# Another fixed order of the steps and other PSUM banks in a four-layer cross-attention kernel

**Profiler page.** The page is one execution under the profiler, slowest core; times in us unless marked ns, Lnnn a source line. Parts: engine busy times, 40 slices in busy tenths (PEclk is TensorE's granted clock), DMA queues, the critical chain, the costliest instruction groups (busy, mean ns, idle before and its releaser), DMA issues.

```text
span 1197.6 us, 35319 instructions
## 1 busy us (share of the span) xinstructions
PE 1178.5 (98%) x13184; PEld 974.1 (81%) x13184; DVE 942.7 (79%) x2298; ACT 849.1 (71%) x2277; POOL 608.6 (51%) x1003
## 2 busy tenths in 40 slices
PE   9999999999999999999999999999999999999998
PEld 8778788787887878788788887878888787888877
DVE  4787887978788697787978788697887879779764
ACT  4777687767867778686767877677786786866543
POOL 3554664646455463654646455473654645363341
PEclk8999999999999999999999999999999999999999
DMA  8401000100100000010000100000000100000000
GB/s 238 142 33 31 2 24 1 31 2 16 33 6 27 5 14 19 11 30 5 24 1 2 44 6 23 8 15 2 22 28 2 31 13 6 8 6 2 1 7 10
DMA packets 27623, 27.91 MB, mean 23 GB/s; under 512 B 11072, under 2 KB 25408, under 8 KB 26816
## 3 DMA queue, kind: packets, MB, share of 16 engines
q1 hardware_dynamic: 26240, 24.99, 6.9%
q10 hardware_dynamic: 1216, 0.66, 0.3%
HBM read 23.53 MB, written 2.10 MB: 21 GB/s over the span
## 4 chain that ended last, share of the span: by engine, by line
PE 88%; DVE 4%; issue 3%; POOL 2%; ACT 2%; DMA 1%; SPq 0%; POOLq 0%; DVEq 0%; ACTq 0%
PE bank L659 10%; PE bank L539 9%; PE bank L932 9%; PE attended L614 9%; PE bank L942 9%; PE bank L599 9%; PE bank L694 6%; PE bank L665 5%; PE bank L720 4%; PE bank L683 4%; PE bank L707 4%; PE bank L652 3%; PE bank L510 2%; PE bank L433 2%; PE bank L711 2%
## 5 line engine op out<-in xcount | busy, mean ns | idle before, releaser
L586 POOL TENSOR_SCALAR p_a<-p_a,rec_a 128x256 f32<-128x256 f32 x512 | 245.9, 498 | 93.2 <-DVE rec_a L560 92.7
L575 ACT ACTIVATE p_a<-bank,nmax_a 128x256 f32<-128x256 f32 x512 | 237.6, 475 | 67.9 <-DVE nmax_a L554 66.8
L554 DVE TENSOR_REDUCE nmax_a<-bank 128x2 f32<-128x512 f32 x256 | 170.5, 680 | 24.0 <-PE bank L539 23.0
L599 PE MATMUL bank<-ident,p_a 128*128 128x128 f32 x1024 | 142.2, 274 | 0.3
L539 PE MATMUL bank<-cc,q_a 64*128 64x256 f32 x1024 | 133.4, 391 | 1.1 <-issue 0.2
L599 PEld LDWEIGHTS bank<-ident,p_a 128*128 128x128 f32 x1024 | 117.0, 141 | 13.2 <-issue 8.0
L614 PE MATMUL attended<-p_a,v_a 128*64 128x256 f32 x1024 | 125.2, 386 | 0.0
L539 PEld LDWEIGHTS bank<-cc,q_a 64*128 64x128 f32 x1024 | 94.7, 186 | 29.1 <-issue 15.2
L575 ACT ACTIVATION_READ_ACCUMULATOR p_a<-bank,nmax_a 128x1 f32 x512 | 104.9, 205 | 0.0
L614 PEld LDWEIGHTS attended<-p_a,v_a 128*64 128x64 f32 x1024 | 67.4, 136 | 41.5 <-issue 11.3
L632 DVE COPY p_a<-bank 128x512 f32<-128x512 f32 x128 | 86.3, 679 | 6.2 <-PE bank L599 5.5
(11 more groups left out here) (265 smaller groups left out, 2855.4 us busy)
## 6 DMA issues: line engine op xcount, KB each, us to landing
xx<-in_x SPq DMA_DIRECT2D x32, 128.0 KB, 3.0
cc<-in_ctx SPq DMA_DIRECT2D x32, 128.0 KB, 2.9
wc<-in_wc SPq DMA_DIRECT2D x3, 1024.0 KB, 7.3
k_c<-in_ctx SPq DMA_DIRECT2D x16, 128.0 KB, 2.3
wb<-in_wb SPq DMA_DIRECT2D x2, 1024.0 KB, 8.5
res_a<-in_x SPq DMA_DIRECT2D x16, 128.0 KB, 2.1
out<-y_out SPq DMA_DIRECT2D x16, 128.0 KB, 1.7
wb<-in_wb SPq DMA_DIRECT2D x2, 512.0 KB, 5.8
```

The lines of the kernel that those rows point to most:

```text
L554: dve.tensor_reduce(nmax_a[:, n, e, :], ps[:, :].rearrange("p (q k) -> p q k", q=KT), AX.X, ALU.max, negate=True).then_inc(A.s["max"], 1)
L575: last = act.activation(p_a[:, j % 2, n, e, qt, :], ps[:, qt * D:(qt + 1) * D], ACT.Exp, bias=nmax_a[:, n, e, qt:qt + 1], accum_out=sum_a[ ...
L586: last = pool.tensor_scalar(p_a[:, j % 2, n, e, qt, :], p_a[:, j % 2, n, e, qt, :], rec_a[:, n, e, qt:qt + 1], 1.0, ALU.mult, ALU.mult)
L599: last = nc.tensor.transpose(ps[:, kt * D + qt * P:kt * D + (qt + 1) * P], p_a[:, j % 2, n, e, qt, kt * P:(kt + 1) * P], ident[:, :])
```

**Timings so far.**

- time, median of 3 (lowest to highest): 1197.53 us (1197.1 to 1198.33)
- the profiled execution: its own time, its span: 1199.37 us, 1197.6 us
- granted TensorE clock, mean: 0.997
- PE busy: 1178.5 us (98%), 13184 matmul instructions
- DVE busy: 942.7 us (79%)
- ACT busy: 849.1 us (71%)
- POOL busy: 608.6 us (51%)
- chain that ended last: PE 88%, DVE 4%, issue 3%, POOL 2%, ACT 2%, DMA 1%
- DMA: 27.91 MB, mean 23 GB/s

**Reference program.**

```python
def reference(x, ctx_2048, mask_BxS2_bf1, mask_BxS2_ik0, mask_1x1xSxS2_fc1, mask_Bx1xSxS2_ff1, ...):
    # x, ctx_2048: (32, 64, 256), float32; masks: keys of 64 per sequence
...
    def _L0_xattn_ref(input, context, gamma, beta, Wq, bq, Wkv, bkv, Wo, bo):   # 8 heads over 256 positions, 64 channels
...
        xn = (input - mu) * jax.lax.rsqrt(var + EPS)      # mean and variance over both axes of a sequence
        xn = xn * gamma[None, :, None] + beta[None, :, None]
        q = jnp.einsum('oc,ncs->nos', Wq, xn) + bq[None, :, None]
        kv = jnp.einsum('od,nds->nos', Wkv, context) + bkv[None, :, None]
...
        att = jax.nn.softmax(jnp.einsum('nhqc,nhkc->nhqk', q * scale, k * scale), axis=-1)
        y = jnp.einsum('nhqk,nhkc->nhqc', att, v)
...
        return input + out
...
    # L1: 16 heads of 16; keys and values from layer norm of the context; tanh(gate) on the output
    # L2: latents attend to [context, latents]; RMS norm; MLP 256 -> 1024 -> 256 with gelu
    # L3: self attention, cross attention to the context, MLP, a layer norm ahead of each
    x = _L0_xattn_ref(x, ctx_2048, ...)
    x = _L1_xattn_ref(x, ctx_2048, mask_BxS2_bf1, ...)
    x = _L2_xattn_ref(ctx_2048, x, mask_BxS2_ik0, ...)
    x = _L3_xattn_ref(x, ctx_2048, mask_1x1xSxS2_fc1, mask_Bx1xSxS2_ff1, ...)
    return x
```

**Change tried.** The strings `ORDER` of all five engines and the string `BANK` are replaced, `WARM_UP` goes from 17 to 25 and `IDLE_WORK` from 63 to 70. The stages' own programs and the numbers of their steps are as before; only the `w` steps grow in number, by 15. At the start PE's string now has 22 `w` steps ahead of the first setup step instead of 16, and three more single ones between the next steps instead of one; SyncE issues the setup's column parameters (`s`) ahead of the first context tile (`k`) instead of behind it. Over the middle, neighbouring letters change places. At the end, the `w` steps begin a little later behind the last `d`.

```diff
@@ -60,8 +60,8 @@
 UNITS = H0
 BANKS = 7
 AHEAD = 4
-WARM_UP = 17
-IDLE_WORK = 63
+WARM_UP = 25
+IDLE_WORK = 70
 SHIFTED_APART = 13
 
 
@@ -107,83 +107,84 @@
 
 ORDER = {
     "sp": (
-        "nkssebsnsssnsnksdfkssdennsdnbbkdefndnnnebynkfnfybkbedenbkfdydnnfkdeyenbfnyknfdnbkynenefnddfykebknybbnnfeekfbny"
-        "fneybdnndkbnfdyneekdbfyfkyyyy"),
+        "nskessbnsssnsfsfbsksnnddendfbndnkbdsnnkeeknbfnbynydendkyndknebkfnydbefbennfkynkeddynfkeebyfnnkndbfnbfdynednbnf"
+        "kybynekynnfbfekefnebyddfkyyyy"),
     "pe": (
-        "wwwwwwwwwwwwwwwwskwnsnksqqnanakkksaadskddkdnddadnsddsdaddaaddddqddqaaddkdkdkddnanabddkbddbdddnaaddbdbddbaanbdd"
-        "ekeedededdddddqqaddekbeeenanaedbebadkgkdgdgbggbdddaabndcdbcecenccdddaadceedcddcdcedqqafddddfddfeeeebannebffefd"
...
-        "dhbccdcbddcaabdhdcdhcdkbcddecaadefedfdfdeedddddffddfkdkwbkefkebeekbehkehhgbbgbgbgegeeewwweckccckhcweeehewwwwec"
-        "wecwwwcwwgcgggfgfwwwfcwwwccwwwwwfccfwwwfkfcwwcwwwwcwhchwwfwwwfwwfhhhffwwwfwwwwfwwwwwwwwwwhwwwhhhh"),
+        "wwwwwwwwwwwwwwwwwwwwwwswnwskwknsqqnaskankkkdasaddkdnddadnddsdaddsaaddddqddqaadddkkkdddnanakbddbddbddddnaaddbbd"
+        "dbaanbddekeeddeeddqddddaqddekeebenanaedbebaddkgkdggbggbdddaabncddbcnececcdddaadceedcddcdceqdqafddddfddfebeeenn"
...
+        "ghgbdhkchbccdbdcddcaabkhhcddcddcbddecaadefedfdfdeedddfddfddfkdkfkebekbeekbehkehhgbbgbgbgegeekeecwwwccchhceeeew"
+        "wwwwwwwwwecwwecwwwcwwgcgggfgfwwfwwwckcccfwwwwcfwwwfwwwwfcwwcwwwwcwhchkfwwwfwwfhhhffwwwwfwwwwfwwwwwwwwwwwhwwwhh"
+        "hh"),
     "act": (
-        "skkqqqqnsaakaandaadaakaddaaaaddaqaaqqqaaddkaaknkaabnadbdadbabdabbabaaaekdadaedqqdqeaeaebeeenqaaendbaagdbggbkaa"
...
-        "cfffccccchkfhhfffffhhh"),
+        "skkqqqnaasanqadkaadaadadakaaaddaqqaaqqaddakkaankaanbdabdabdbadabbabaaaeaaddkeqqddeqaqeaeebeenaanedbaadgbggbaab"
+        "kbdabcdaeaaccaadcccdceaaqqqqfddeaeebeaenenfefffabfdkkkagaaggahdabcbhbhkckbdabadaaccecacacddaafdedqeeqqeqeebenf"
...
+        "fcffccccchfhkhfffffhhh"),
     "dve": (
-        "nsnkknknnnknsnnnnsnanankakaansssaasadaadnabnnanaknsaddkaaansnaaannddkaaaakeaakddaaadnaaannaanadkdbbbbbbanbaabd"
...
-        "ffffhfffffffffhfhhhhhhh"),
+        "nnsnnknkkknnnsnnnsanaskasansaknaaasndaadannknnaanadskdnaaasknaananddakaaaakaddaaabnaaandnakaadndbbbbbabbnbadab"
+        "dbbabnananbeaanabaaanennedadneeeeededaeeafdaekbneaanaaeaegggbgbbgabbbbdgkgndbeaabgbbacccbnkacnnbdknanbcnkaacae"
...
+        "ffffhfffffffhfffhhhhhhh"),
     "pool": (
-        "ssknkaaaaakaaanaaaaakakaaaaaaaaaabbaaaneaeaaaaeeekagaekaagaacbcabacancacaeaacceaffaaeekffeeaagffkgahkaakhccbca"
...
-        "aaccaccgaaaffaaeaeffaaffkkkhehegbbekgcecccceeccgffccffkcffcchcchffffffhh"),
+        "ssknakaaakaaaanaaaaakkaaaaaaaaaaabbkaanaeaaeaaaeeaeeaaggaakacbcbaaeacancacaacceffaaageekffeeaaffkgahhaackccaba"
+        "baccaanaacckeaeaffaaeekffeeaffkaggaaaakhchacncabbackccaacaeaaeffaaeeffeegkkffaahgkhaackcabaacabccaanaeagcceaaf"
...
 }
 BANK = (
-    "01234560125346012536454014503623613463450215064210365426452160345215641620356142504365204365120463546513426025"
-    "61561053260415326043215643251643250160413602451346143641560234154356315643015423560142106120614325061342534502"
...
-    "4163524163502416350216")
+    "01234560146523014623401602465321541651364263456231046524562345106230624230512463105631205631420516341623401506"
+    "12632465032146503216450136240351462013520143652051060561453026146214625146235041652304532534250136421530645360"
...
+    "1054632105462103546201")
 
 
 def fill_places():
```

More of the change, by code:

```diff
@@ L115 @@
[L115 to L124, removed]
@@ L125 @@
-        "dhbccdcbddcaabdhdcdhcdkbcddecaadefedfdfdeedddddffddfkdkwbkefkebeekbehkehhgbbgbgbgegeeewwweckccckhcweeehewwwwec"
-        "wecwwwcwwgcgggfgfwwwfcwwwccwwwwwfccfwwwfkfcwwcwwwwcwhchwwfwwwfwwfhhhffwwwfwwwwfwwwwwwwwwwhwwwhhhh"),
-    "act": (
-        "skkqqqqnsaakaandaadaakaddaaaaddaqaaqqqaaddkaaknkaabnadbdadbabdabbabaaaekdadaedqqdqeaeaebeeenqaaendbaagdbggbkaa"
[L129 to L137, removed]
-        "cfffccccchkfhhfffffhhh"),
@@ L139 @@
-    "dve": (
-        "nsnkknknnnknsnnnnsnanankakaansssaasadaadnabnnanaknsaddkaaansnaaannddkaaaakeaakddaaadnaaannaanadkdbbbbbbanbaabd"
[L141 to L159, removed]
-        "ffffhfffffffffhfhhhhhhh"),
@@ L161 @@
-    "pool": (
-        "ssknkaaaaakaaanaaaaakakaaaaaaaaaabbaaaneaeaaaaeeekagaekaagaacbcabacancacaeaacceaffaaeekffeeaagffkgahkaakhccbca"
[L163 to L167, removed]
-        "aaccaccgaaaffaaeaeffaaffkkkhehegbbekgcecccceeccgffccffkcffcchcchffffffhh"),
+        "wwwwwwwwwwwwwwwwwwwwwwswnwskwknsqqnaskankkkdasaddkdnddadnddsdaddsaaddddqddqaadddkkkdddnanakbddbddbddddnaaddbbd"
@@ new lines @@
+        "dbaanbddekeeddeeddqddddaqddekeebenanaedbebaddkgkdggbggbdddaabncddbcnececcdddaadceedcddcdceqdqafddddfddfebeeenn"
+        "aebffefdkkfkaagdkgggddhgknkhbdddkckbchcchbhacbdadndbddaaecceecdddcdeeddfdddfdqqfddeeeebnaanebffefdkdkaakfddgkg"
+        "gnggddbahkdddchkccnbcbhacbhdkkhbcddedcaacdedecededdfdddfdqqfddeeeebanaefnfefbkkkfaadkgkkgnggdhgbdhhhkkdchcccbb"
+        "ddacbdddndbadddeaaceceddcdeceqqddfdddfdfddeeebeannefbefaaafgkgkdfdkdgkgkgdhkknhbchkccchhddacbbddddbnaddcbddcea"
+        "aceedcdeeddfdddfdqfddeeebeaqnebfaafefdkkkfangkkggbdkghgndhbdchbhcchnccddaabdkdkbddcecddaaceeddceddeddfdddfdqfd"
@@ new lines @@
+        "deeeennqaeffafbekkbfkaagdkgnkkdkddgbddhgghkhchchccacdbddbdnabddddbcceaaceeddceeddqfdddfdfaqddeeebennaeffbafekk"
+        "kfdddnkgkdggggnbddaahkddhchbddcccbddcabkkdbhdchecaaceedcededdfdddfdqfddeeeeqnanebffefbkkfkaaagkkdgngdkkhgghbdh"
+        "chkcnbcbdcddcabddddbhaddccdeaaceecdddeeddfdddfdqfddeeeenqaeffnfekkbkaagkdbfggbadgkgnhddkkkhddcbhhcccbhacbdddda"
+        "ddcnbdceaaceecdddeeddqfdddfdfddeeebenqaanebffefdkkakgdfkgggngbahkndkhkhcbdbcccddcaabddkdhbcdhceddaaceedcdddeed"
+        "dfddddfqqfddeebeenanaebffefdkkfgaadggdkgkgnbhkkdknhchbcccbddcabddhdkdhbccaddaaceddedecededdfdddfdqfddeeebeqane"
@@ new lines @@
+        "ffbefanaagkfgkdgkdgkghdbdnhkkchccbnckbddcaabddhdhbdckceddaacdeeddcdeeddqqfdddfdddfebeebeanenffefkkkfaaakgkdggk"
+        "ghgbdhkchbccdbdcddcaabkhhcddcddcbddecaadefedfdfdeedddfddfddfkdkfkebekbeekbehkehhgbbgbgbgegeekeecwwwccchhceeeew"
+        "wwwwwwwwwecwwecwwwcwwgcgggfgfwwfwwwckcccfwwwwcfwwwfwwwwfcwwcwwwwcwhchkfwwwfwwfhhhffwwwwfwwwwfwwwwwwwwwwwhwwwhh"
+        "hh"),
+    "act": (
+        "skkqqqnaasanqadkaadaadadakaaaddaqqaaqqaddakkaankaanbdabdabdbadabbabaaaeaaddkeqqddeqaqeaeebeenaanedbaadgbggbaab"
+        "kbdabcdaeaaccaadcccdceaaqqqqfddeaeebeaenenfefffabfdkkkagaaggahdabcbhbhkckbdabadaaccecacacddaafdedqeeqqeqeebenf"
+        "aaefnffafbakdkakgagdgaahdkcdbaabbbchhabckacdcecacaadafddeqeqqeeebqeenfaefffanfabkakkadgagkgahhhbdcbacbkbabdadc"
+        "aadecacacdcaaeqqqfdqdeeeeebefaenffabnfaagfkakadkggakdhakchbhcbabdbdabccaacdeccaadaaefddeeqqbeeeefqfnaqbeaffaaf"
+        "dkkakagkaagghbndbhbchcbabcdckadaacceaacdaadfeddeeeeqenqefnqfqffeafabkakakbgdaakakdggbhbhchacabdabdcbaaccdeccaa"
+        "daaefddqqeqqeaeeeebnaffnffeafabkkkadgagkgdahabcbdaadbbchbhkcaaccecdacaadaefddeeqqeeeqefnfqneffbafakbkkagadakag"
+        "gkhahcbdbahbbcbdacdacaacecdacaadeafddeeeqeeenqfqfqeffafnakbkkaadgbaaggkhabdbhcahbkcbabddaccaaeccacaaddaefddqqe"
+        "eebeeenqfqafneaffaafkkdkggbgaahkbdakbcahbchbaadbdcccaeacacadadaefddqqeeqqeeebnefaaefbffnfakkgaaagdkgadkhbcbahb"
+        "bchdbadckcaaaccacedadaaefddeqeeqeeebfqfneaffqafbnaagkaakgdkgaahdbkcbhbbhckabaacddcacecacadadaqqfdqdeeqebeeeenf"
+        "befnfffakakkaagadaggahakcbbkbdhbchbcaacdccdacaeaafdadaffddfffekekkbeebeeeehbkbgbbgbghekceheceeeeececcccgggfcff"
+        "fcffccccchfhkhfffffhhh"),
@@ new lines @@
+    "dve": (
+        "nnsnnknkkknnnsnnnsanaskasansaknaaasndaadannknnaanadskdnaaasknaananddakaaaakaddaaabnaaandnakaadndbbbbbabbnbadab"
+        "dbbabnananbeaanabaaanennedadneeeeededaeeafdaekbneaanaaeaegggbgbbgabbbbdgkgndbeaabgbbacccbnkacnnbdknanbcnkaacae"
+        "ccdcacnccaacccanecccaddcnancfffeeaeefeaeaddfedefffeffnfeafffefffakegfggnagfhgaabhadgfhgnahaangcknndckcbcbbbbnb"
+        "hebbbkakbbchbchnaccaccbcaddncaacbcnaacccacnknneeacakdcafdffeaefeeedfedffedeffefnefaafffeafffaeangkgaefggadgfan"
+        "kdhngaghbaghahccnabbbcabcbnnbbbanhbnbkdbcnnbchaaccccdacbknccchbkcccafcnaaaeckaedcaffdfefaeeeedfdeffefefdfeffen"
+        "affkfeffaneaafkggafegagagakhahfnhnaghgndbnkgnbcbahcbcbbbhckbdbhbacbnbbcaccccabdandbccaaccanacacneccneaaadckdnc"
+        "feffeaefeeedfdfefefdfefkekfafnffeafnfefgagaggagafaagkfhanhahngbdkhdgcanccacknbbhbbbbhcbbnkbbnkhcbebacccacfcdca"
+        "cdbacacnbcnccdnaananceeaacdffkfaeefaeeedfekdffffedefefefffafnakfeafaaeggafggagfanaaahkhbgnhgbbnhbbdbbbbgcckcnf"
+        "ncenbhhcnbacbdbncccnccahccacbcdkbndaacanccnaaaaaceaecfddffeafeeeedfekdfeffeefkefnffkffdfnffaaekfeagabgaggfgaan"
+        "hanhaakhgdhdknbbnbgbbbbgbccnnbchfcekbbhabhcacaccaccdkdccaacabccnabccnbcadankecknneadcffafaeefaeeeefddffafefade"
+        "efekfnffnfaafffneafeaggggafnhgnahgndnkgnfdhgneccbhcbabbbabbkabnncdababahcdabcbcchcabcnacknccccbcckcadhaakceaae"
```

(50 more changed lines are left out.)

**Estimate beforehand.** The prediction took TensorE to bound the kernel, so only idle time, lower-clock time and the tail could be won. It summed 3 - 0.7 + 0.5, about 2.8 us, to 1194.7 us, range 1190.5 to 1200.0 us.

**Effect.** The edit hardly moved the run time (-0.35%).

| | before | after |
|---|---|---|
| time, median | 1197.38 us (1196.9 to 1198.33, 6 runs) | 1193.63 us (1192.25 to 1194.12, 6 runs) |
| ratio | | 0.9965, 95% interval [0.9952, 0.9978] |
| profiled execution: time, span | 1199.37 us, 1197.6 us | 1192.25 us, 1190.5 us |
| its mean granted clock | 0.997 | 0.999 |
| PE busy | 1178.5 us (98%) | 1176.5 us (99%) |

The kernel is 4.2 us faster by the ratio (0.0035 of 1197.4 us). The profiled pair is 7.1 us apart, because the profile of before is one of its slower executions and that of after the fastest of its six; so a stretch of the traces tells where time went, and the medians tell how much. TensorE's busy time falls by 2.0 us although 15 more `w` matmuls run, so a busy TensorE also holds time that does not show as idle.

What follows compares the result with a forecast made beforehand.

Steps and rivals of the forecast that it cites:

- 3 us won at the start: At 12 to 18 us, clock at 0.50: half of those 6 us is lost and would come back if warm-up holds the clock.
- 0.7 us lost in the tail: In the tail, seven more idle matmuls cost 1.7 us at most, counted as 0.7 us because they fill waits.
- 0.5 us won in the middle: Over the middle's 1,100 us, some 5 us could be won and as much lost; a gain of 0.5 us was counted.
- new collisions: In the middle, clashes brought by the new order could lose as much as the some 5 us that could be won.
- the room: In the middle, some 5 us over 1,100 us if every 200 us went from 2.16 us idle to 0.80.
- warm-up matmuls keep the clock up and give back 3 us: At the start, eight further ones fill 1.36 us of idle time; given a little over even odds of returning 3 us.
- the start's term: The start's clock gain: 3 us in the likeliest case, about 1.7 us as expected gain.
- The idle matmuls of the tail: Seven more, at most 0.24 us each where TensorE had work; in the tail they fill waits, so 0.7 us in all.
- The other side: Clock still falls, middle waits 1.4 us more per 200 us, ending at 1202 us; slower by over 0.2% given 0.20.

**Why the time came out as forecast though half of the reasons were wrong.**

The time fell by 4.2 us (ratio 0.9965, interval 0.9952 to 0.9978) where 2.7 us was forecast, and 1193.63 us lies in the range of 1190.5 to 1200.0 us. But the sum was made of terms that were wrong in opposite ways: 3 us won at the start, 0.7 us lost in the tail and 0.5 us won in the middle were forecast, and the parts measured a loss of 2.2 us, nothing, and a gain of 5.5 us. That the total came out near is luck.

- **The main cause: the new order and banks of the middle.** Put alone into the kernel before, between 77 and 1101 us and with the DMA order left as it was, they made it 5.5 us faster (ratio 0.9954, interval 0.9941 to 0.9968). In the traces of before and after the same work of this stretch is done 6.7 us sooner, and TensorE's waits in it fall from 26.1 us in 146 places to 19.3 us in 115 by one way of counting, but by only 1.5 us by another. So the runs show that the gain sits in the new order and banks of this stretch; that TensorE waits less there is read from the traces, and how much of the gain that is stays open. The forecast had this term as 0.5 us, a tenth of what was measured. The step that failed was to let new collisions take back nearly all of the gain (5 us as the room, and as much to be lost by new collisions), for which it had no row. Its room was not right either: the two rows that it named, 2.16 and 0.80 us of idle time in 200, make 7.5 us over 1,100 us, and all four rows of the middle brought to the best one make 3.8 us; and idle time, from which it was taken, fell by only 3.0 us (7.75 to 4.78 us) while 6.7 us were won.
- **Spread, not one event.** With the new order only up to 442 us the trace gains 3.4 us there and nothing behind; the rest comes from 442 us on. Once past the first 77 us, kernels with the same order keep their distance within a few tenths of a microsecond over 1000 us, so what is won or lost there comes with the order and not by chance. The one exception seen is a stop of 2.72 us near 163 us in the middle with its own DMA order (last section).
- **Order or banks.** By the first count, of the 6.8 us of waits that went 2.6 us were for a bank to be released and 4.2 us for data of another engine. Both kernels nearly always fill the bank that was released first (1599 of 1665 fills before, 1607 after, by the traces), so the bank string follows the order rather than adding to it. New banks on the old order, or one engine's new string with the others' old ones, were not run: in each of these combinations engines wait for one another forever. How the 5.5 us divide between strings stays open.
- **The other step that failed: warm-up matmuls keep the clock up and give back 3 us.** The eight further ones alone made the kernel 1.2 us slower (ratio 1.001, interval 1.0001 to 1.0019). With them the granted clock still fell: 1.00 from 12 to 14 us, 0.66 from 14 to 16 and 0.50 from 16 to 18 in the trace, against 0.50 from 12 to 18 us before, and that trace is a favourable one, since eight of eleven executions had the same mean clock as before's, 0.997. The fall comes after a stretch of small matmuls and waits between 9 and 14 us that the warm-up does not cover; in the kernel after, TensorE even sits idle for 1.35 us of the 2 us from 14 to 16. The 0.50 is the 1.2 GHz level of the two. The Trainium skill has in "TensorE: Matmul & The Clock Gate", Part 1, that throttled is the default and activity releases it; this trace agrees, with clock 0.50 behind a start of small matmuls and waits and 1.00 over every stretch of 200 us of the middle.
- **The size of the start's term.** The forecast put the loss by the lower clock at 3 us, half of the 6 us at 0.50. Executions of before with a mean clock of 0.999 had a median of 1197.43 us (13 of 33), those with 0.997 had 1198.66 us (20): 1.2 us for about half of the time at the lower clock (the trace of before, at 0.997, has 0.50 from 12 to 18 us; that of after, at 0.999, has 0.70 from 14 to 16 and 0.50 from 16 to 18 us), so by estimate some 2.5 us for all of it. And the 1.36 us that TensorE sat idle until the first context tile landed, which the warm-up was to fill, is the largest of five traces with the same start: the others have 0.95, 0.79, 0.20 and none.
- **What the warm-up costs.** In the kernel after, the first setup transposes begin at 7.73 us, because these transposes stand behind 22 instead of 16 warm-up matmuls (7.65 to 8.40 us in three traces with 22, 6.56 to 7.39 us in five with 16), and what hangs on them (setup, norm, query projections) comes later. The whole start of the change alone, to 77 us, made the kernel 2.2 us slower (ratio 1.0018, interval 1.001 to 1.0027).
- **The idle matmuls of the tail.** The prediction counted 0.7 us for seven more. The tail of the change alone gave a ratio of 1.0 (interval 0.9992 to 1.0009), and the traces put it at a gain of 0.2 to 0.3 us: they stand in waits.
- **The account.** 5.5 us won in the middle, 2.2 us lost at the start and 0 in the tail leave 3.3 us, beside the 4.2 us measured (interval 2.6 to 5.7 us). The 5.5 us were measured with the DMA order of before. The middle with its own DMA order won 2.9 us, and 3.5 us over its executions without a second fall of the clock, which would leave 0.7 or 1.3 us; yet the whole change has that DMA order and none of its six executions shows that fall. Why it comes out better than this sum stays open.
- **The other side.** The forecast's way to a slower kernel was a fallen clock and more waits in the middle. The clock did fall; the middle went the other way.

**What to carry to other kernels.**

Where one engine is busy for 98 to 99% of the time, its idle time does not tell what a new order can win; here it fell by 3.0 us while 6.7 us were won. Count the distances between its instructions above their usual ones too, with more than one choice of the usual one, and ask which semaphore came last. Before one trace is taken as typical, compare its time and mean clock with those of the other executions; two of the traces here came from an end of their eleven. Work that is put in front to keep a clock up has to be checked against what it delays; here the first real step stood behind it. And when two orders share points at which the same steps are done on every engine, cut there and run the parts by themselves: one stretch lost 2.2 us and another won 5.5 us in a change that looked like 4 us.

**What the runs showed of the hardware that was not expected.**

- **TensorE stopped inside a group of matmuls during a large load, probably for want of instructions.** With the middle of the change alone, but its DMA order with it, 2 MB of weights were loaded from 154 us on and TensorE stopped for 2.72 us within a group of matmuls; then the granted clock was 0.66 over 5 us, and the trace was 4.5 us behind. By their mean clock, 0.996, six of eleven executions probably had this. With the load back at 55 us and all else the same the stop was gone, and the kernel went from 2.9 to 5.5 us faster; the five executions without that clock stood at 3.5 us, so the stop accounts for a part of the difference. The kernel after has the same load at 154 us and no stop, so the load alone does not bring it. That the instruction fetch was what waited is read from the trace (the 16 KB packet of queue q8 starts at 162.89 us, and at 158.39 us in the kernel after, which did not stop) and was not tested by itself. The Trainium skill says in "Runtime: NRT & Kernel Launch", Instruction fetch mechanics, that instructions are fetched in 16 KiB blocks over a queue of their own and that the cost is "mostly hidden"; the size agrees (109 packets, 1.79 MB), and if the reading is right, one such fetch was not hidden here. The kernel before shows a shorter stop, between two groups, during the loads at its start, which the kernel with only a new tail does not show:

```profile
37.31 1.10 PE L1301 MATMUL bank<-wc,e_p 128*128 128x256 f32 x4 [1.08 <-issue]
```

- **The start varies, the rest hardly does.** The profiled executions of before and of the kernel with only a new tail run the same code up to 1101 us; they are 1.6 us apart at 77 us and 1.4 us at 1094 us. One source is that stop of 1.08 us. Another is the clock: in every trace the first warm-up matmuls start 0.43 us apart and the later ones 0.22 us, though the clock column says 1.00 for both, and the change comes anywhere between 4.4 and 6.7 us.
